# Layernorm, quantized feed-forward and causal attention on 8 cores: other cores' rows also normalized in transposed layout, weights transposed on TensorE

### What does this kernel compute?

```python
xn = layernorm(x)                                   # x: (2, 8192, 1024)
q, k, v = xn @ Wq, xn @ Wk, xn @ Wv
s = softmax(causal(q @ k.T) / 32) @ v
g = silu((silu(xn @ wg.T) * (xn @ wu.T)) @ wd.T)    # wg, wu, wd: int weights / 127, hidden 3072
out = x + s * g
```

### Which lines change?

No DMA transposes are left. The weights of each unit and the result of each query tile are transposed on TensorE against the identity and copied out of PSUM by ScalarE; `LAG` goes from 3 to 2, the scores have two PSUM slots and the transposes two others. The host also hands over the other cores' rows transposed (`xot`). For each of the 48 tiles the means and 1/sqrt are written by GpSimd's queue to DRAM, read back broadcast to all partitions, GpSimd subtracts the means from the transposed tile, VectorE multiplies, and the result is stored to `kT_s`, as are the own transposed tiles; keys are loaded from there by plain DMA. Row tiles from 16 on have 4 buffers in place of 8 (2 in place of 3 in the "d" steps, where the transposed tile has one). Six key and six value buffers take the place of four each; all loads of attention are issued by SP; the last units are reordered and the last tile is finished in two halves.

```diff
+UNITS = [(sb, t) for sb in range(6) for t in tiles_of(sb)]
+UNITS += [(6, 12), (6, 13), (6, 15), (7, 15), (6, 14), (7, 14)]
...
+LAG = 2
...
+        if 0 <= n - 1 < NU:
+            order.append(("pt", n - 1))
...
+        if n in TAKE:
...
+SCORE_RING = [w for w in ATT if w[0] in ("qk", "vo")]
+TRANS_RING = [w for w in ATT if w[0] in ("pt", "yt")]
+SLOT = {w: k % 2 for ring in (SCORE_RING, TRANS_RING) for k, w in enumerate(ring)}
+BEFORE = {w: ring[k - 2] for ring in (SCORE_RING, TRANS_RING) for k, w in enumerate(ring) if k >= 2}
...
+            def load_columns(x):
+
+                if x < X1:
+                    if x >= 20:
+                        s.wait_ge(s_tm, x - 19)
+                    else:
+                        s.wait_ge(s_norm, x - 3)
+                    s.dma_start(out=xtt[:, x % 4, :, :].rearrange("p c q -> p (c q)"),
+                                in_=xot_h[x - 16]).then_inc(s_xtl[x % 4], 16)
+                else:
+                    if x > X1:
+                        s.wait_ge(s_tm, x - 16)
+                    s.dma_start(out=xtt2[:].rearrange("p c q -> p (c q)"),
+                                in_=xot_h[x - 16]).then_inc(s_xtl2, 16)
+
+            def load_means(x):
+
+                s.wait_ge(s_ms[x % 4], 16 * ((x - 16) // 4 + 1))
+                if x >= 18:
+                    s.wait_ge(s_tm, x - 17)
+                s.dma_start(out=mrb[:, x % 2, :, :].rearrange("p q a -> p (q a)"),
+                            in_=st_s[x - 16].partition_broadcast(128)).then_inc(s_mb[x % 2], 16)
 
             def store_rows(x):
                 b, jj = tile_rows(x)
...
+            def store_transposed(x):
+                b, jj = tile_rows(x)
+                if x < 16:
+                    s.wait_ge(s_te, x + 1)
+                else:
+                    s.wait_ge(s_tm, x - 15)
...
-                s.dma_start_transpose(out=kbuf[b % NKB][:, jj, :, :],
-                                      in_=xn_s[b, jj]).then_inc(s_kl[b % NKB], 16)
...
                     if x >= 16:
                         store_rows(x)
+                        if x - 16 < 16:
+                            store_transposed(x - 16)
+                        if x >= X1 and x + 1 < NX:
+                            load_means(x + 1)
+                        store_transposed(x)
+                        if x + 4 < X1:
+                            load_columns(x + 4)
+                        if x + 2 < X1:
+                            load_means(x + 2)
+                        if x >= X1 and x + 1 < NX:
+                            load_columns(x + 1)
...
+            s.wait_ge(s_su, NSTEP)
+            for jj in range(4):
+                load_values(1, jj)
...
-                    s.dma_start_transpose(out=pT[k][:, 0:4 * nb, :],
-                                          in_=pb[:, n % NP, 0:512 * nb]).then_inc(s_pt[k], 16)
...
-                g.tensor_tensor(rstd[:, x:x + 1], veps[:, x:x + 1], half[:, 0:1],
+                g.tensor_tensor(mv[:, x, 1:2], veps[:, x:x + 1], half[:, 0:1],
                                 ALU.pow).then_inc(s_pw, 1)
+                if x >= 16:
+                    g.wait_ge(s_pw, x + 1)
+                    g.dma_start(out=st_s[x - 16].rearrange("(q a) -> q a", a=2),
+                                in_=mv[:, x, :]).then_inc(s_ms[x % 4], 16)
...
+            def subtract_means(x):
+
+                if x < X1:
+                    g.wait_ge(s_xtl[x % 4], 16 * ((x - 16) // 4 + 1))
+                else:
+                    g.wait_ge(s_xtl2, 16 * (x - X1 + 1))
+                g.wait_ge(s_mb[x % 2], 16 * ((x - 16) // 2 + 1))
+                src = columns_of(x)
+                mean = mrb[:, x % 2, :, 0].unsqueeze(1).broadcast_to([128, DC, 128])
+                g.tensor_tensor(src, src, mean, ALU.subtract).then_inc(s_sb, 1)

...
+                    if 15 <= x < X1 - 1:
+                        subtract_means(x + 1)
...
+            def scale_columns(x):
+
+                v.wait_ge(s_sb, x - 15)
+                if x < X1:
+                    dst = kst[:, x % 4, :, :]
+                    if x >= 20:
+                        v.wait_ge(s_ks[x % 4], 16 * ((x - 16) // 4))
+                else:
+                    k = x - X1
+                    dst = kst2[:, k % 2, :, :]
+                    if k >= 2:
+                        v.wait_ge(s_ks2[k % 2], 16 * (k // 2))
+                scale = mrb[:, x % 2, :, 1].unsqueeze(1).broadcast_to([128, DC, 128])
+                v.tensor_tensor(dst, columns_of(x), scale, ALU.mult).then_inc(s_tm, 1)
...
+                for hf in range(2):
+                    lo, hi = hf * 512, (hf + 1) * 512
+                    v.wait_ge(s_vo, 2 * f + 1 + hf)
+                    v.scalar_tensor_tensor(out=dst[:, lo:hi], in0=pr[:, lo:hi],
+                                           scalar=linv[:, t:t + 1], in1=gr[:, lo:hi],
+                                           op0=ALU.mult, op1=ALU.mult).then_inc(s_fl, 1)
+                    v.wait_ge(s_fl, hf + 1)
+                    v.tensor_add(dst[:, lo:hi], dst[:, lo:hi], xr[:, lo:hi]).then_inc(s_al2, 1)
...
+            def empty_weights(n):
+                nb = len(unit_blocks(n))
+                a.wait_ge(s_pt, n + 1)
+                if n >= 2:
+                    a.wait_ge(s_av, n - 1)
+                a.activation(out=pT[:, n % 2, 0:4 * nb, :].rearrange("p k q -> p (k q)"),
...
+            def transpose_weights(n):
+                ring_free(("pt", n))
+                nb = len(unit_blocks(n))
+                dst = trans_of(("pt", n), 512 * nb)
+                t.wait_ge(s_ex, n + 1)
+                for k in range(4 * nb):
+                    ins = t.transpose(dst[:, k * 128:(k + 1) * 128],
+                                      pb[:, n % 2, k * 128:(k + 1) * 128], ident[:])
+                ins.then_inc(s_pt, 1)
...
+        xot = np.ascontiguousarray(
+            xo.reshape(48, 128, DC, 128).transpose(0, 3, 2, 1)).reshape(48, 128, DM)
```

More of the change, by code:

```diff
@@ L88, in norm_order @@
                 order.append(("no", w[1] + 2))
+            order.append(("tm", w[1]))
         else:
@@ L107, in tiles_of @@
 def tiles_of(sb):
-    tiles = list(range(2 * sb, NT))
-    return tiles if sb < 7 else tiles[::-1]
-UNITS = [(sb, t) for sb in range(8) for t in tiles_of(sb)]
+    return list(range(2 * sb, NT))
+UNITS = [(sb, t) for sb in range(6) for t in tiles_of(sb)]
+UNITS += [(6, 12), (6, 13), (6, 15), (7, 15), (6, 14), (7, 14)]
 NU = len(UNITS)
 UNIT = {u: n for n, u in enumerate(UNITS)}
+FIRST_UNIT = {sb: min(UNIT[(sb, t)] for t in tiles_of(sb)) for sb in range(8)}
 LAST_UNIT = {sb: max(UNIT[(sb, t)] for t in tiles_of(sb)) for sb in range(8)}
-FIN = [t for sb in range(8) for t in tiles_of(sb) if t // 2 == sb]
+FIN = [t for sb, t in UNITS if t // 2 == sb]
 PLACE = {t: f for f, t in enumerate(FIN)}
[L118 to L121, removed]
+SPOT = {b: b % 4 if b < 12 else (4, 5, 0, 1)[b - 12] for b in range(NT)}
+NTH = {b: sum(1 for c in range(b) if SPOT[c] == SPOT[b]) for b in range(NT)}
+LAG = 2
 def unit_blocks(n):
@@ L130, in units_of_tile @@
     return [UNIT[(sb, t)] for sb in range(t // 2 + 1)]
-TAKE = {UNIT[(t // 2, t)] + LAG + (4 if t < 2 else 1): t for t in range(NT)}
-PROJ = {n + (2 if t < 14 else 1): t for n, t in TAKE.items()}
-STEPS = NU + LAG + 3
+TAKE = {UNIT[(t // 2, t)] + LAG + (8 if t < 2 else 1): t for t in range(NT)}
+PROJ = {n + 1: t for n, t in TAKE.items()}
+STEPS = NU + LAG + 2
 def parts_by_unit():
+    window = {1: (5, 13), 6: (FIRST_UNIT[4] + 1, FIRST_UNIT[6] - 2),
+              7: (FIRST_UNIT[5], FIRST_UNIT[7] - 2 - LAG)}
+    for sb in range(2, 6):
+        window[sb] = (LAST_UNIT[sb - 2], FIRST_UNIT[sb] - 2)
     parts = {}
-    for sb in range(1, 8):
-        first = LAST_UNIT[sb - 2] if sb >= 2 else 4
-        room = (16 if sb == 1 else len(tiles_of(sb - 1))) - (6 if sb == 1 else 1)
+    for sb, (first, end) in window.items():
         for part in range(8):
-            n = first + part * room // 8
+            n = first + part * (end - first) // 8
             parts.setdefault(n, []).append((2 * sb + part // 4, part % 4))
@@ L294, in build @@
         s_xl = [sem("s_xl%d" % k) for k in range(8)]
-        s_xl2 = [sem("s_xm%d" % k) for k in range(3)]
+        s_xl2 = [sem("s_xm%d" % k) for k in range(2)]
+        s_xtl = [sem("s_xtl%d" % k) for k in range(4)]
+        s_xtl2 = sem("s_xtm")
+        s_ms = [sem("s_ms%d" % k) for k in range(4)]
+        s_mb = [sem("s_mb%d" % k) for k in range(2)]
+        s_sb = sem("s_sb")
+        s_tm = sem("s_tm")
         s_bn = sem("s_bn")
@@ L303, in build @@
         s_xo = sem("s_xo")
-        s_xs = [sem("s_xs%d" % k) for k in range(8)]
-        s_xs2 = [sem("s_xt%d" % k) for k in range(4)]
+        s_xs = [sem("s_xs%d" % k) for k in range(4)]
+        s_xs2 = [sem("s_xt%d" % k) for k in range(2)]
+        s_ko = sem("s_ko")
+        s_ks = [sem("s_ks%d" % k) for k in range(4)]
+        s_ks2 = [sem("s_kt%d" % k) for k in range(2)]
```

(173 more changed lines are left out.)

239 lines of the change are left out of this document (116 added, 123 removed).

### What did one profiled run look like?

One profiled execution on the slowest core, in us unless ns is written; L12 is line 12 of the kernel. 1 busy time (PEld: TensorE's weight loads), 2 busy tenths in 40 slices (PEclk: granted clock), 3 DMA queues, 4 the chain that ended last, 5 costly groups with the idle time before them and its releaser, 6 DMA issues.

```text
span 1207.7 us, 16647 instructions; the slowest of 8 cores (1178.7 to 1207.7 us)
## 1 busy us (share of the span) xinstructions
PE 1125.0 (93%) x5202; PEld 512.6 (42%) x5264; DVE 477.7 (40%) x728; ACT 209.2 (17%) x364; POOL 92.6 (8%) x159
## 2 busy tenths in 40 slices
PE   4799999999999999999993399999999999999997
PEld 2344444444444444444441144444444444444443
DVE  5553444444432123222111034444444444445554
ACT  3331111111111110111010011111121211121110
POOL 2221111111110001111000000000000000000000
PEclk9899999999999999999997699999999999999999
DMA  8679983339332936733239968347346556668992
GB/s 283 197 206 191 197 236 96 105 111 229 62 70 45 164 53 172 194 99 103 88 101 78 103 126 207 91 97 157 79 93 135 135 101 151 133 123 197 234 218 88
DMA packets 197013, 167.60 MB, mean 139 GB/s; under 512 B 159168, under 2 KB 159168, under 8 KB 194624
## 3 DMA queue, kind: packets, MB, share of 16 engines
q1 hardware_dynamic: 176480, 101.51, 36.8%
q10 hardware_dynamic: 16704, 41.95, 13.0%
q0 software_dynamic: 3744, 23.07, 12.8%
HBM read 117.74 MB, written 33.55 MB: 125 GB/s over the span
## 4 chain that ended last, share of the span: by engine, by line
PE 90%; DMA 4%; another core or an unknown queue 2%; DVE 1%; issue 1%; ACT 1%; ACTq 0%; POOL 0%; SPq 0%; DVEq 0%; POOLq 0%
PE ps L944 20%; PE ps L884 14%; PE ps L837 13%; PE ps L844 13%; PE ps L927 12%; PE pst L927 7%; PE ps L870 5%; PE ps L971 4%; PE ps L855 2%; DMA wgi<-wgu 2%; DMA pT<-pb 1%; PE pst L971 1%; DMA xst<-xq 0%; PE pst L818 0%
## 5 line engine op out<-in xcount | busy, mean ns | idle before, releaser
L944 PE MATMUL ps<-xbuf,pT 128*128 128x512 bf16 x1056 | 243.4, 382 | 44.5 <-DMA pT<-pb 41.0
L837 PE MATMUL ps<-xnq,wgu_b 128*128 128x512 bf16 x768 | 184.3, 383 | 1.4 <-ACT xnq L707 1.4
L844 PE MATMUL ps<-xnq,wgu_b 128*128 128x512 bf16 x768 | 182.7, 381 | 0.0
L944 PEld LDWEIGHTS ps<-xbuf,pT 128*128 128x128 bf16 x1088 | 106.5, 98 | 174.9 <-issue 50.3
L884 PE MATMUL ps<-wd_b,hact 128*128 128x512 bf16 x752 | 164.9, 379 | 2.2 <-DVE hact L564 1.4
L927 PE MATMUL ps<-kbuf,qt 128*128 128x512 bf16 x680 | 155.0, 380 | 0.0
L564 DVE TENSOR_TENSOR hact<-silu,ps 128x512 bf16<-128x512 bf16 x96 | 66.0, 688 | 210.3 <-PE ps L844 201.6
L837 PEld LDWEIGHTS ps<-xnq,wgu_b 128*128 128x128 bf16 x768 | 75.6, 99 | 93.3 <-issue 5.2
L844 PEld LDWEIGHTS ps<-xnq,wgu_b 128*128 128x128 bf16 x768 | 75.5, 98 | 91.9 <-issue 2.2
L884 PEld LDWEIGHTS ps<-wd_b,hact 128*128 128x128 bf16 x768 | 75.1, 98 | 92.1 <-issue 1.7
L721 ACT ACTIVATE silu<-ps 128x512 bf16<-128x512 f32 x96 | 57.3, 597 | 261.6 <-PE ps L837 261.6
(11 more groups left out here) (54 smaller groups left out, 554.2 us busy)
## 6 DMA issues: line engine op xcount, KB each, us to landing
xst<-xo SPq DMA_DIRECT2D x48, 512.0 KB, 5.5
xbuf<-xn_s ACTq DMA_DIRECT2D x64, 256.0 KB, 4.5
xn_s<-xnr SPq DMA_DIRECT2D x48, 256.0 KB, 5.3
wgu_b<-wgu POOLq DMA_DIRECT2D x20, 512.0 KB, 8.0
xst<-xq SPq DMA_DIRECT2D x16, 512.0 KB, 15.1
xres<-xq ACTq DMA_DIRECT2D x16, 512.0 KB, 5.1
out<-oacc ACTq DMA_DIRECT2D x16, 512.0 KB, 3.2
wd_b<-wd POOLq DMA_DIRECT2D x3, 2048.0 KB, 32.1
```

The costliest lines, as they stand in the source:

```text
L837: ins = t.matmul(ps[:, lo:lo + 512], wgu[:, hb % WG, 0, c, :], xnq[:, 4 * qb:4 * qb + 4, c, :], start=(c == 0), stop=(c == DC - 1))
L844: ins = t.matmul(ps[:, lo + 512:lo + 1024], wgu[:, hb % WG, 1, c, :], xnq[:, 4 * qb:4 * qb + 4, c, :], start=(c == 0), stop=(c == DC - 1))
L944: ins = t.matmul(ps[:, 2048 + hf * 512:2048 + (hf + 1) * 512], pT[n % NPT][:, 4 * i + jj, :], xbuf[slot][:, jj, hf * 512:(hf + 1) * 512], ...
```

### How fast was the old version?

| what | value |
|---|---|
| time, median of 3 (lowest to highest) | 1208.8 us (1205.9 to 1340.81) |
| the profiled execution: its time, its span | 1209.19 us, 1207.7 us |
| spans of the 8 cores | core 0 1207.7 us; the others 1178.7 to 1190.7 us |
| PE busy on core 0 | 1125.0 us (93%) |
| DVE, ACT, POOL busy on core 0 | 477.7, 209.2, 92.6 us |
| PE waits on core 0: for a transposed weight tile (DMA, pT) | 41.0 us in 2 waits, the longest 28.2 us |
| PE waits on core 0: for the first row tiles (DVE, ACT) | 24.5 us |
| queue with the row loads (q10) | 16704 packets, 41.95 MB, 13.0% of 16 DMA engines' span |
| load of one 512 KB row tile, issue to landing | 5.5 us median |

### What happened to the run time?

Run time went up by 27.0%.

The kernel takes 1534.9 us (median of 4, 1531.9 to 1543.1) against 1211.2 us: 1.270 times as long, 95% interval 1.262 to 1.278. All 8 cores of the profiled execution take about as long, 1519.7 to 1541.6 us. A kernel can also run in a second, slower state, at a lower clock of some cores: the run of 1340.8 us of the kernel before was in it and is left out of the ratio, and so was one die in the experiment with the small transposed loads, which is read on cores 4 to 7 alone.

The account below looks back on a forecast made before the run. TensorE was taken to bound the kernel. Slowest core: 1190 + 37 (transposes) - 11 (entry to attention) - 3 (tail) = 1213 us; with 10 us of feed-forward waits, likeliest 1222 us, range 1198 to 1262 us.

Parts of the forecast that it names:

- the term for waits before attention: Feed-forward part: some 28 MB added to busy DMA, plus the down projection's single-buffer chain, 10 us for both together.
- the chain of the single buffer in the down projection: Down projection: 5.5 us load, subtraction, product and similar-length store, against 10.4 us of matmuls a step; within the 10 us.
- Saturation by the added bytes: First 16 foreign tiles: DMA saturates (43 MB in 145 us); with a slow down-projection chain 40 us, giving 1253 us.
- The transposes on TensorE: Attention: 656 added transposes of 57 ns count in full on TensorE, 37 us on every core.
- the tail: End of the kernel: finishing in two halves, reordered, wins back perhaps 3 us.
- The entry to attention: Start of attention: removing waits for DMA transposes of weights wins back 43 us on core 0, 11 us on core 1.

### Why was the prediction wrong?

The prediction gave 1222 us (its terms, 1213 + 10, make 1223), within 2% as the likeliest outcome, and 1253 us for the worst case it named; the kernel takes 1534.9 us. The main cause: GpSimd writes the means and 1/sqrt of each of the 48 foreign tiles (128 rows of another core) to DRAM as 8 bytes from each of 128 partitions, and with these writes in the kernel its other transfers are slow: a row load lands in 12.8 us, without them in 6.9 to 8.6 us. With a contiguous copy of 1 KB in place of each write, still waited for, the kernel took 1294.6 us, 240 of the 324 us less; with the read-back freed from the write it took 1461.2 us, and 1284.4 us once the writes themselves were left out as well, 177 us less though nobody waited for them.

- **The step that failed** is the term for waits before attention, given as 10 us from the added megabytes, 28 MB, and from the chain of the single buffer in the down projection. Against 458.4 and 165.5 us the part up to the down projection took 685.5 us and the down projection 245.9 us, 227 and 80 us more. The term weighed the transfers by bytes; the 48 KB of means weighed nothing in it, and their cost was left out. From 100 to 400 us the hardware queue took 66.7% of 16 engines' time for 33.84 MB after, 0.667 x 300 x 16 / 33.84 = 95 engine-us per MB; with the contiguous copies 63.5% for 53.40 MB, 57 per MB; before 26.0% for 25.26 MB, 49 per MB. With the read-back freed from the write it was 85 per MB, and 60 with the writes left out as well. The Trainium skill, "DMA: Bandwidth & Descriptors", section "Specifications", says that below 512 B a transfer is done as read-modify-write. By itself that doesn't tell the two forms apart: the copies ran as elements of 64 bytes, below 512 too, and the kernel with them took 240 us less; how the small writes slow others no run here shows.
- **The loop through DRAM** (write, read-back broadcast, subtraction, next write) was not in the prediction at all. It stands in the chain of waits, but is worth 74 us only while the writes slow it, and 10 us (1294.6 to 1284.4) without them, which is within what single runs may differ by. Moving the 1/sqrt and the write ahead of the subtraction gave 1515.7 us.
- **Saturation by the added bytes** was named as the strongest way to slower, at 40 us together with a slow chain in the down projection. A second cost of about that size is there under the first: without the writes and the wait the part before the down projection still took 512.5 us, 54 us more than before, at 0.91 to 0.97 DMA share and 194 to 245 GB/s. That the added bytes are its cause is argued from these figures and not shown, since no run took bytes away without the writes. The down projection took 165.8 us there, as before, and 169.6 us with the contiguous copies, so its single buffer is quick enough without the writes. Cutting the transposed loads to an eighth while the writes stayed gave 95 us, compared on cores 4 to 7; reading the means back to one partition 47 us. Both presumably help by giving the slowed engines less to do.
- **The transposes on TensorE**, 656 of 57 ns, 37 us, are near enough: on core 1 of both kernels attention took 563.5 us before and 610.2 us after, with 18.1 and 34.1 us of TensorE's waits at its entry (11.1 + 7.0 and 25.2 + 8.9), so 545.4 and 576.1 us net of them: 31 us more, against 37 less 3 for the tail. The other changes of attention (buffers, `LAG`, the copies out of PSUM) are in these 31 us too.
- **The entry to attention** was to win back 11 us on core 1, and lost 16. The wait on DMA transposes is gone, but VectorE's first maximum now stands behind the last foreign tiles, which end late, and the first transposes wait 25.2 us for exponentials. Without writes and wait these still waited 21.4 us: VectorE's fixed order keeps the tail of that work ahead of attention. On core 0, where 43 us were to come back, the 41.0 us of waits there stayed (28.7 + 12.3 after its first scores), and were 28.4 us (19.4 + 9.0) without the writes and the wait, so this term would have missed without the writes too.
- **The clock**: the granted clock averaged 0.70 to 0.88 from 100 to 400 us, that is 1.2 in place of 2.4 GHz for part of the time, in windows in which TensorE was busy 39 to 71%; it was 1.00 before, at 99 to 100% busy. This adds to the loss beside the waits; in the run without the writes it was 1.00 again in the window in which TensorE was busy 98.8%.

What stays open is by which mechanism the small writes slow the other queue; whether it is the size of the pieces, their number (128 against 16), or that they are read from 128 partitions; and whether the same 128 x 8 bytes would do so from another queue. None of these was tried. The runs of the experiments are single ones but for the one with the small transposed loads; the differences that are used are from 47 to 240 us. The kernel before took 1212 to 1229 us beside them, on several chips: against the kernel before of the same chip the freed read-back stands 249 us higher, the contiguous copies 72 us and the kernel without the writes 55 us.

### What carries over to other kernels?

Count a transfer's pieces and their size before its bytes: 48 writes of 1 KB in 8-byte pieces cost this kernel 177 to 240 us. A column of statistics might be written to DRAM as one contiguous row (transposed on chip first), or kept on chip; neither was run here. When most transfers of a profile have become slow at a full DMA share but few GB/s, look for the smallest transfers, and test by replacing each with a contiguous copy of the same bytes, or by leaving it out with its wait. An in-order queue that waits for such a write holds back all loads behind it, so the wait that the profile names first (here the row loads) need not be the cause.

### What did the runs show of the hardware?

The cost of small writes to other transfers was not expected. By themselves they occupy little: in the trace's records of single DMA packets the 48 writes are 768 packets of 64 bytes that take 13 us together. Yet against the kernel with the contiguous copies the hardware queue's engine time per MB went from 57 to 95 us, and a row load from 6.9 to 12.8 us. The same records show where: the median packet of 4 KB takes 159 ns in every run, but of the packets of 2 and 4 KB 303 to 764 a core took over 2 us in the kernel after and the four experiments that keep the small writes, 6 to 33 in the two without them and 4 to 21 before. On the slowest core after these were 573 of 60,672 packets and 1866 us, close to half of what packets of these sizes took longer in all than with the contiguous copies. GpSimd's subtraction of 128x1024 f32 took 2.37 us (48 of them, 113.8 us) and VectorE's product of the same inputs, with a bf16 result, 1.22 us. The Trainium skill, "GPSIMD Engine Reference", section "Engine selection", puts GpSimd at about half of VectorE's speed for two inputs, and the trace agrees. With 46 of the 48 read-backs cut from 128 partitions to one, beside the small writes, the kernel took 47 us less.
